# ScalarE's activation tables loaded by hand, none inside a loop

### What is the reference?

```python
# layer norm(x + attention(x)), then layer norm(x1 + mixture_of_experts(x1)); x is (2, 1024, 128)
q = (x @ Wq + bq).reshape(B, S, H, Dh)              # 16 heads of 8
latent = x @ Wl + bl                                # 32 wide
k = (latent @ Wk + bk).reshape(B, S, H, Dh)
v = (latent @ Wv + bv).reshape(B, S, H, Dh)
scores = jnp.einsum('bihd,bjhd->bhij', q, k) * SCALE
attn = jax.nn.softmax(scores, axis=-1)
out = jnp.einsum('bhij,bjhd->bihd', attn, v).reshape(B, S, D) @ Wo + bo
...
ri = jnp.concatenate([xf, _stats(xf)], -1)          # 6 statistics of each token
h = jax.nn.gelu(ri @ r1_w.T + r1_b, approximate=False)
probs = jax.nn.softmax(h @ r2_w.T, -1)              # 32 experts
topp, topi = jax.lax.top_k(probs, TOPK)             # 2 of them
...
up = jnp.einsum('eci,eji->ecj', xe, w_up)           # at most 80 tokens per expert
gate, upv = jnp.split(up, 2, axis=-1)
hact = jax.nn.silu(gate) * upv
ye = jnp.einsum('ecj,eoj->eco', hact, w_down)
# plus one smaller silu block for each of 16 pairs of experts; outputs weighted and added
```

### What was edited?

Seven table loads are written into ScalarE's program (`preload_act_table`), and with one written by hand the compiler places none. The first replaces a one-element Sqrt that brought its table with it; its result tile `warm` goes. The others stand ahead of the attention loop, ahead of each switch between GeLU and Exp in the router, and ahead of the expert loop. The second GeLU load stands ahead of the copies of the last transposes; before, the compiler had it behind them.

```diff
--- before.py
+++ after.py
@@ -111,7 +111,7 @@
 
         longest, kmax = sb("longest", [P, 1]), sb("kmax", [B * QUAD, 1])
         gate, flag = sb("gate", [B * QUAD, 1]), sb("flag", [1, 1], I32)
-        top1, warm = sb("top1", [1, 1]), sb("warm", [1, 1])
+        top1 = sb("top1", [1, 1])
         mx, shp = sb("mx", [P, BT]), sb("shp", [BT, NSPLIT, P], BF16)
         shr = sb("shr", [BT, P])
         zero = sb("zero", [P, 4, D])
@@ -653,8 +653,7 @@
                 return PS[:, bank:bank + 2, :].rearrange("p c t -> p (c t)")
 
 
-            act.wait_ge(s["zero_set"], 1)
-            act.activation(warm[:, :], zero[0:1, 0, 0:1], ACT.Sqrt)
+            act.preload_act_table(ACT.Sqrt)
             act.wait_ge(s["bias_in"], 48)
             for b in range(B):
                 for c in range(2):
@@ -688,6 +687,7 @@
             act.wait_ge(s["bound_ready"], 1)
             for b in range(B):
                 act.dma_start(shift_d[b * H:(b + 1) * H, 0, :], bound[b * QUAD:b * QUAD + H, :]).then_inc(s["bound_stored"], 16)
+            act.preload_act_table(ACT.Exp)
 
             def exps(it, before={}):
                 for g in range(BODY_EXPS):
@@ -732,18 +732,23 @@
 
             for q in range(3):
                 transposed(q)
+            act.preload_act_table(ACT.Gelu)
             for q in range(3):
                 gelu(q)
             last4 = slice(12, 16)
             act.wait_ge(s["dev_ready"], 1)
             act.activation(sq[:, last4, :], dev[:, last4, :], ACT.Square).then_inc(s["sq_ready"], 1)
+            act.preload_act_table(ACT.Exp)
             router_exp(0)
             act.wait_ge(s["ln_done"], 4)
             act.activation(dev[:, last4, :], xres[:, last4, :], ACT.Abs).then_inc(s["stat_abs"], 1)
             act.activation(sq[:, last4, :], xres[:, last4, :], ACT.Square).then_inc(s["stat_sq"], 1)
+            act.preload_act_table(ACT.Gelu)
             transposed(3)
             gelu(3)
+            act.preload_act_table(ACT.Exp)
             router_exp(1)
+            act.preload_act_table(ACT.Silu)
 
             act.nop(nofuse=True).then_inc(s["y_ready"], 4)
             with act.Fori(0, GRP // RING) as it:
```

### Where does the old version spend its time?

The page is one execution under the profiler, slowest core; times in us unless marked ns, Lnnn a source line. Parts: engine busy times, 40 slices in busy tenths (PEclk is TensorE's granted clock), DMA queues, the critical chain, the costliest instruction groups (busy, mean ns, idle before and its releaser), DMA issues.

```text
span 483.2 us, 6914 instructions
## 1 busy us (share of the span) xinstructions
PE 411.9 (85%) x2463; PEld 165.3 (34%) x2468; DVE 217.7 (45%) x440; ACT 307.5 (64%) x320; POOL 106.7 (22%) x101
## 2 busy tenths in 40 slices
PE   8985999999999999999999999999057799979500
PEld 2621222222222212222242232364023489969500
DVE  4482044214412441244157888759989222212163
ACT  2744899999999999999978989834000013312226
POOL 9200030000000000000001110101600577777602
PEclk9857999999999999999999999977659989989955
DMA  4269699424000440005311000000000048720062
GB/s 131 65 177 215 198 332 425 143 54 77 0 0 13 87 100 0 0 0 100 66 35 43 2 0 24 1 20 1 1 0 1 21 117 276 267 82 17 15 178 87
DMA packets 27005, 40.72 MB, mean 84 GB/s; under 512 B 3784, under 2 KB 16528, under 8 KB 26984
## 3 DMA queue, kind: packets, MB, share of 16 engines
q1 hardware_dynamic: 24872, 38.66, 27.9%
q0 software_dynamic: 2048, 1.72, 1.5%
q10 hardware_dynamic: 64, 0.07, 0.1%
HBM read 31.45 MB, written 9.90 MB: 86 GB/s over the span
## 4 chain that ended last, share of the span: by engine, by line
PE 63%; issue 11%; DVE 8%; ACT 7%; DMA 6%; POOL 3%; ACTq 0%; SPq 0%; POOLq 0%; DVEq 0%
PE PS L425 23%; PE PS L446 23%; ACT probs L703 4%; PE PS L606 4%; PE PS L628 2%; DMA xrow<-x_d,gidx 2%; PE PS L478 2%; POOL xrow L1263 1%; DVE xres L1158 1%; POOL routed_d L1269 1%; PE PS L611 1%; PE PS L363 1%; PE PS L629 1%; DMA shift_d<-bound 1%; DMA xT_s<-in_xT 1%
## 5 line engine op out<-in xcount | busy, mean ns | idle before, releaser
L703 ACT ACTIVATE probs<-PS 128x1536 f32<-128x1536 f32 (+1 forms) x176 | 240.5, 1412 | 29.6 <-PE PS L425 27.9
L425 PE MATMUL PS<-qst,kst 96*128 96x512 bf16 x512 | 138.7, 388 | 7.8 <-DMA qst<-shift_d 5.1
L446 PE MATMUL PS<-probs,vst 128*32 128x512 f32 x1024 | 136.7, 606 | 0.1
L425 PEld LDWEIGHTS PS<-qst,kst 96*128 96x128 bf16 x512 | 37.4, 98 | 149.2 <-ACT probs L703 101.8
L904 DVE LOAD_MASK_SELECT den<-PS x16 | 0.2, 14 | 145.1 <-PE PS L446 145.1
L761 ACT ACTIVATE sil<-PS 128x320 f32<-128x320 f32 (+1 forms) x32 | 11.8, 371 | 72.0 <-PE PS L606 69.2
L906 DVE RECIPROCAL den<-den 128x512 f32<-128x512 f32 x16 | 53.6, 3353 | 0.6
L1210 POOL COPY vst<-v_s 128x256 f32<-128x256 f32 x8 | 3.2, 401 | 184.9 <-PE PS L446 143.5
L1263 POOL DMA_INDIRECT xrow<-x_d,gidx x32 | 31.1, 971 | 38.5 <-issue 38.2
L446 PEld LDWEIGHTS PS<-probs,vst 128*32 128x32 f32 x1024 | 20.2, 108 | 55.3 <-issue 53.8
L352 PE MATMUL PS<-zero 128*128 128x512 bf16 x116 | 36.3, 476 | 2.3 <-DVE zero L787 1.5
(11 more groups left out here) (207 smaller groups left out, 378.7 us busy)
## 6 DMA issues: line engine op xcount, KB each, us to landing
ring<-in_wgroups SPq DMA_DIRECT2D x16, 960.0 KB, 7.0
kst<-kparts_d SPq DMA_DIRECT2D x24, 192.0 KB
qst<-qparts_d SPq DMA_DIRECT2D x24, 192.0 KB
kparts_d<-k_parts SPq DMA_DIRECT2D x10, 256.0 KB, 4.6
routed_d<-zero SPq DMA_DIRECT2D x8, 256.0 KB, 3.3
rt<-routed_d SPq DMA_DIRECT2D x8, 256.0 KB, 4.7
qparts_d<-q_parts SPq DMA_DIRECT2D x6, 256.0 KB, 5.5
xT_s<-in_xT SPq DMA_DIRECT2D x2, 512.0 KB, 5.2
```

The costliest lines, as they stand in the source:

```text
L425: mm = pe.matmul(PS[:, 3 * (g % 2) + k % GU, :], kst[u][:, hd, c * P:(c + 1) * P], qst[u][:, hd, ih * QH:(ih + 1) * QH], start=True, stop= ...
L446: mm = pe.matmul(PS[32 * hd:32 * hd + 32, 6 + u, :], vst[u][:, c, hd, :], probs[:, of % ERING, k % GU, :], start=(c == 0), stop=(c == BT - 1),
L703: act.activation(probs[:, g % ERING, 0:n, :], PS[:, 3 * (g % 2):3 * (g % 2) + n, :], ACT.Exp, scale=SCALE).then_inc(s["exp_done"], 1)
```

### What were the times without the change?

| | before |
|---|---|
| median of 3 runs | 484.27 us (484.06 to 485.7) |
| span of the profiled execution | 483.2 us |
| TensorE matmul busy | 411.9 us (85%) |
| ScalarE busy | 307.5 us (64%) |
| VectorE busy | 217.7 us (45%) |
| GpSimd busy | 106.7 us (22%) |
| chain that ended last, by engine | TensorE 63%, issue 11%, VectorE 8%, ScalarE 7%, DMA 6%, GpSimd 3% |
| its largest lines | scores L425 23%, values L446 23%, exponentials L703 4% |

### What happened to the run time?

About level: a run takes 0.44% less time than it did.

The changed kernel takes 482.65 us (median of 20 runs) beside 484.85 us for the kernel before in the same comparison: 2.2 us less, a ratio of 0.9956 with a 95% interval of 0.9935 to 0.9976. The forecast was 482.3 us.

A forecast was written before the change was run, and what follows sets the result against it. TensorE was taken to set the pace in the attention, passing score groups to and from ScalarE. Two loop loads at 1.06 us, taken as 2.0 us, and nothing for the others: 484.27 - 2.0 = 482.3 us, range 481.1 to 483.8.

The forecast's parts named there:

- Price of one load by comparing equal stretches: Attention loop: eleven groups with the load take 16.97 us, without it 15.91 us, so one load costs 1.06 us.
- the allowance: Attention loop: the turn of the loop may leave some 0.05 us each, so 2.0 us taken instead of 2.1.
- Why less than 1.28 us: Attention loop: part of a load's 1.28 us is absorbed where ScalarE would have waited anyway, so it costs 1.06 us.
- The other loads priced at nothing: Router and expert loop: moving the GeLU load and removing the load at 419.55 were forecast to gain nothing.
- VectorE set the time there: Router: VectorE goes through the first twelve tiles without a wait, so the earlier GeLU load gains nothing.
- The way to a slower time: Attention and router: TensorE waits return both gains and the GeLU load delays copies 1.28 us; 485.5 us, slower chance 0.05.
- a delay of the last transposed copies: Router, part of the slower case: the GeLU load, now ahead of these copies, delays them by its 1.28 us.

### Why the prediction came true, and where it was only roughly sized

The main cause: two table loads inside the attention loop, one at each turn between looped passes, held up ScalarE for 1.28 us each; TensorE, which sets the pace there, lost some 0.97 us to each. Without them the attention takes 1.96 us less, and the kernel 482.65 instead of 484.85 us (ratio 0.9956, 0.9935 to 0.9976, which is 1.2 to 3.2 us).

- **Price of one load by comparing equal stretches.** ScalarE takes the exponentials of the attention's score groups, and eleven groups are one period of its pattern. The prediction took eleven with the load (16.97 us) less eleven without (15.91 us), 1.06 us, and allowed 0.05 us for the turn itself, a figure for which it gave no row. Measured: 16.00 us across a turn without a load, so 0.97 us; the turn costs some 0.09 us by itself. The step held, with the allowance a little short: 2.0 us were forecast for both loads, and 1.96 us came.
- **Why less than 1.28 us.** The prediction said that ScalarE would have waited anyway. With the load, eleven groups hold two waits of 0.30 us; without it they hold three. One wait of 0.30 us is what is absorbed, and 1.28 - 0.30 = 0.98 us is left; TensorE's matmuls across the turn took 3.38 us with the load and 2.40 without, the same 0.98 us. With a second load of another set behind the first, the eleven groups took 18.26 us, 1.29 more: once that wait was used up, nothing more was absorbed.
- **It is the load, not the loop's turn.** With one load placed at group 33 of 44, far from the turn, the eleven groups with it took 16.97 instead of 15.91 us, the three looped passes lost 3.19 us together, and the kernel took 486.98 beside 485.23 us for the kernel before (ratio 1.0049, 1.0009 to 1.0089).
- **The other loads priced at nothing.** With the first activation (the one-element Sqrt), the GeLU load behind the last transposed copies and the SiLU load in the expert loop all put back, and the attention loop free, the attention from group 12 of the first pass to the last run of five exponentials took 237.39 us, the same as in the changed kernel; in the kernel before it took 239.35 us. With the attention load alone put back, the time returned to that of the kernel before (ratio 1.0001, 0.9959 to 1.0042). The GeLU load in the router now ends in an idle gap, and GeLU waits 1.41 us for TensorE behind it. The prediction had VectorE set the time there; that was a near tie. VectorE's own work and the matmuls behind GeLU, for which it waits next, ended at 333.75 and 333.69 us before and at 331.00 and 330.99 us in the changed kernel, whose chain that ended last runs through GeLU and these matmuls. In the expert loop TensorE waits for gathered tiles with or without the load. A gain there of some tenths of a microsecond remains possible: the part behind the attention took 182.81 us before and 182.42 us in the changed kernel, and the times of the run with these parts put back (ratio 0.9972, 0.9933 to 1.0010) leave room for it.
- **The way to a slower time.** The prediction feared that TensorE's waits would give the gain back. They didn't: from 62 to 240 us its waits for exponentials fell from 1.5 us to none, and ScalarE's waits for scores rose only from 9.0 to 9.7 us, with two waits more. It also named a delay of the last transposed copies by the earlier GeLU load. That didn't come either, by 0.12 us: the load ended at 324.05 us, the matmuls that the copy waits for ended at 324.17 us.

The profiled span fell by 3.1 us, more than the times. Of this, 1.96 us lie in the attention; 0.75 us lie in the opening (from the start to group 12 of the attention) and 0.39 us behind the attention. The cause of these two stays open. The prediction didn't price the dropped first activation (the one-element Sqrt). Five traces without it came through the opening in 60.14 to 60.41 us and two with it in 61.04 and 61.89 us; but in the kernel before it ended 6.63 us ahead of ScalarE's next instruction, which waited for a DMA, and no run puts it back alone. The interval of the times, 1.2 to 3.2 us, doesn't tell 1.96 us from 3.1 us. The forecast of 482.3 us started from 484.27 us, the median of three runs, where that of 20 is 484.85 us; so the two differences, 2.0 us forecast and 2.2 us measured, say more than the times' nearness, and of them the 1.96 us in the attention are what the mechanism accounts for.

The Trainium skill, page "ScalarE: Activation LUTs", section "What ACT_TABLE_LOAD costs", gives 1283 ns for a load and a drain of about 1380 ns with every switch to another set, 2.66 us in all. The trace agrees on the load (1.28 us) and shows no such drain here: with a Sqrt and an Exp load between two exponentials, two switches, it was 2.59 us from the end of one exponential to the start of the next (106.58 to 109.17). With the one load at the turn, of the Exp table that was in use already, it was 1.31 us (107.21 to 108.52). Here the measurement decides.

### What carries over to other kernels?

A table load that the compiler puts at the head of a loop's body repeats in every pass; in a timeline it shows as ACT_TABLE_LOAD inside the loop, although only one function is used there. Loading by hand ahead of the loop takes it out. Its price is found by taking an equal number of groups with and without it, and one such load is worth its time less the waits it swallows, if the engine that it feeds sets the pace. Where that engine waits for something else, as in the router and the expert loop here, moving or removing a load showed no gain clear of the noise.

### What did the runs show of the hardware that was not expected?

- Two loads at a turn made TensorE wait 1.51 and 0.52 us at both turns. After the first, the granted clock stayed at 1.00; after the second it fell to 0.61 and 0.53 over 4 us, near its 1.2 GHz level, and that turn lost 1.59 us more. Why the two turns differ stays open. With one load the waits were 0.22 and 0.52 us, and no fall was seen. In the Trainium skill, page "TensorE: Matmul & The Clock Gate", the section "HAM oscillation — how this bites in real kernels" describes waits for DMA, longer than these, that bring the clock down, so that the work behind them runs at half rate. The second turn shows that effect (eight value matmuls in 1.94 instead of 1.06 us) behind shorter waits; the first, with the same waits, doesn't.
- Of two loads of the same set in a row the trace shows one, so the second had to be of another set to run there at all. The same load ahead of the attention loop and at the head of its body was kept: both ran ahead of the first pass, for 1.28 us each, while ScalarE was waiting for scores.
